# Gated-slot attention: sums by ScalarE, the output turn inside the v projection, the running sum one step sooner

### What does this kernel compute?

```python
q, k, v = heads(x @ Wq), heads(x @ Wk), heads(x @ Wv)
s = clip(heads(x @ Ws), -32, 32)
z = cumlogsumexp(s, axis=time)
# both scans decay their state by exp(z[t-1] - z[t]) and add with weight p = exp(s - z)
ok = scan_k(q * 64**-0.5, k, p)          # (slots) per token
pv = softmax(ok, axis=-1)                # the slot softmax
o  = scan_v(pv, v, p)                    # (128) per token
g  = x @ Wg
o  = o * rsqrt(mean(o**2, axis=-1) + 1e-5) * g_norm_weight
out = (o * g * sigmoid(g)) @ Wo
```

### What was edited?

Four things are moved. The exponentials of the slot softmax become four, one for each head, with the negated maximum as bias, and ScalarE accumulates their sums; the subtraction and the sum of VectorE go. The squares become four in the same way, and VectorE's sum of them goes; VectorE's gating waits for the squares. TensorE turns the outputs between the two halves of the v projection instead of ahead of it. GpSimd adds E of step H+1 to the running sum at the end of step H instead of at the start of step H+1. In ScalarE's program the exponentials come ahead of the copy of the turned outputs, and the split of the running sum comes after the tanh of the gate.

```diff
 # TensorE, step
                 last.then_inc(c["p_ok"], 1)
+                if nxt:
+                    project(H + 1, n, "v", group_next, chunks=(0,))
                 if prev:
                     turn_o(H - 1, n)
                 if nxt:
-                    project(H + 1, n, "v", group_next)
+                    project(H + 1, n, "v", group_next, chunks=(1,))
                     project(H + 1, n, "g", group_next)
 # ScalarE, step
+                act.wait_ge(c["max_out"], done(H))
+                act.wait_ge(c["w_out"], done(H - 2))
+                act.wait_ge(c["sum_sq"], done(H - 2))
+                for h in range(GH):
+                    last = nc.scalar.activation(prob[:, b, h, :], okv[:, b, h, :], ACT.Exp, bias=okmax[:, b, h:h + 1],
+                                                accum_out=esq[:, b, 0, h:h + 1])
+                last.then_inc(c["exp_out"], 1)
                 if prev:
                     o_high(H - 1, n)
-                act.wait_ge(c["e_add"], done(H))
-                nc.scalar.copy(esum_hi[:, b, :], esum[:, b, :]).then_inc(c["esum_hi"], 1)
-                act.wait_ge(c["sub_out"], done(H))
-                act.wait_ge(c["w_out"], done(H - 2))
-                act.wait_ge(c["sum_out"], done(H - 2))
-                nc.scalar.activation(prob[:, b, :, :], okv[:, b, :, :], ACT.Exp).then_inc(c["exp_out"], 1)
...
                 if nxt:
                     tanh_g(H + 1, n)
+                act.wait_ge(c["e_add"], done(H))
+                nc.scalar.copy(esum_hi[:, b, :], esum[:, b, :]).then_inc(c["esum_hi"], 1)
+                if nxt:
                     e_turned(H + 1, n)
                     qk_turned(H + 1, n)
                 act.wait_ge(c["p_o"], done(H))
-                act.wait_ge(c["ss_out"], done(H - 1))
-                nc.scalar.activation(pairs(sq[:]), ps_os, ACT.Square, scale=DV ** -0.5).then_inc(c["sq_out"], 1)
+                act.wait_ge(c["ms_eps"], done(H - 2))
+                for h in range(GH):
+                    last = nc.scalar.activation(sq[:, h, :], ps_o(h), ACT.Square, scale=DV ** -0.5,
+                                                accum_out=ms[:, b, 0, h:h + 1])
+                last.then_inc(c["ss_out"], 1)
 # VectorE, o_gate
-                dve.wait_ge(c["p_o"], done(G))
+                dve.wait_ge(c["ss_out"], done(G))
 # VectorE, step
-                nc.vector.tensor_reduce(okmax[:, b, :], okv[:, b, :, :], AX, ALU.max).then_inc(c["max_out"], 1)
-                dve.wait_ge(c["max_out"], done(H))
-                nc.vector.tensor_tensor(okv[:, b, :, :], okv[:, b, :, :],
-                                        okmax[:, b, :].unsqueeze(2).broadcast_to([P, GH, M]), ALU.subtract)\
-                    .then_inc(c["sub_out"], 1)
+                nc.vector.tensor_reduce(okmax[:, b, :], okv[:, b, :, :], AX, ALU.max, negate=True)\
+                    .then_inc(c["max_out"], 1)
...
-                dve.wait_ge(c["sum_sq"], done(H - 2))
-                nc.vector.tensor_reduce(esq[:, b, 0, :], prob[:, b, :, :], AX, ALU.add).then_inc(c["sum_out"], 1)
...
-                dve.wait_ge(c["sq_out"], done(H))
-                nc.vector.tensor_reduce(ms[:, b, 0, :], sq[:], AX, ALU.add).then_inc(c["ss_out"], 1)
 # GpSimd: the addition to esum becomes sum_e(H, b, first), which waits for p_z and e_out as before; step 0's is
 # done ahead of the loop
-                pool.wait_ge(c["sum_out"], done(H))
+                pool.wait_ge(c["exp_out"], done(H))
...
+                if nxt:
+                    sum_e(H + 1, 1 - b, next_first)
                 pool.wait_ge(c["sum_eps"], done(H))
                 pool.wait_ge(c["ss_out"], done(H))
```

More of the change, by code:

```diff
@@ L276, in abc_stage @@
                  "p_bt", "p_y", "p_o", "qk_out", "qt_out", "et_out", "e_out", "v_out", "th_out", "ot_hi", "exp_out",
-                 "wt_out", "sq_out", "rz_out", "at_out", "clip_out", "ot_lo", "ok_out", "max_out", "sub_out",
-                 "s_add", "sum_out", "w_out", "gate_out", "bt_out", "y_add", "ss_out", "r_add", "o_out", "og_out",
+                 "wt_out", "rz_out", "at_out", "clip_out", "ot_lo", "ok_out", "max_out",
+                 "s_add", "w_out", "gate_out", "bt_out", "y_add", "ss_out", "r_add", "o_out", "og_out",
                  "e_add", "sum_sq", "sum_eps", "ms_eps", "ms_pow", "e_lo", "esum_hi", "esum_lo",
@@ L486, in _ @@
             prime(act, *(c[n] for n in ("qk_out", "qt_out", "et_out", "e_out", "v_out", "th_out", "ot_hi", "exp_out",
-                                        "wt_out", "sq_out", "esum_hi")))
+                                        "wt_out", "ss_out", "esum_hi")))
             def high(part, g):
@@ L594, in _ @@
         def _(dve):
-            prime(dve, *(c[n] for n in ("rz_out", "at_out", "clip_out", "ot_lo", "ok_out", "max_out", "sub_out",
-                                        "s_add", "sum_out", "w_out", "gate_out", "bt_out", "y_add",
-                                        "ss_out", "r_add", "o_out", "og_out", "out_stat", "out_aggr", "out_norm")))
+            prime(dve, *(c[n] for n in ("rz_out", "at_out", "clip_out", "ot_lo", "ok_out", "max_out",
+                                        "s_add", "w_out", "gate_out", "bt_out", "y_add", "r_add", "o_out", "og_out", "out_stat", "out_aggr", "out_norm")))
             def clip(H):
@@ L815, in bias_out, with sum_e @@
                 nc.gpsimd.tensor_tensor(X[:, tile, :], X[:, tile, :], f_bias[:], ALU.add)
-            def step(H, b, tile_after_next, first=False, split_for=None, nxt=True, tile_two=None, tile_three=None):
+            def sum_e(H, b, first):
                 pool.wait_ge(c["p_z"], done(H))
@@ L825, in step @@
                         .then_inc(c["e_add"], 1)
+            def step(H, b, tile_after_next, next_first=False, split_for=None, nxt=True, tile_two=None, tile_three=None):
                 if nxt:
@@ L867, in _ @@
             e_low(0, 0)
+            sum_e(0, 0, True)
             for g in range(NG):
@@ L870, in _ @@
                 more = g < NG - 1
-                step(H0, 0, 1, first=True)
-                step(H0 + 1, 1, CH + 1, first=True)
+                step(H0, 0, 1, next_first=True)
+                step(H0 + 1, 1, CH + 1)
                 if more:
@@ L883, in _ @@
                      tile_two=None if more else CH - 2, tile_three=None if more else 2 * CH - 3)
-                step(H0 + STEPS - 1, 1, CH if more else None, nxt=more, tile_two=None if more else 2 * CH - 2,
+                step(H0 + STEPS - 1, 1, CH if more else None, next_first=True, nxt=more, tile_two=None if more else 2 * CH - 2,
                      tile_three=None if more else CH - 2)
```

### What does the profiler show before the change?

The page is one execution under the profiler, slowest core; times in us unless marked ns, Lnnn a source line. Parts: engine busy times, 40 slices in busy tenths (PEclk is TensorE's granted clock), DMA queues, the critical chain, the costliest instruction groups (busy, mean ns, idle before and its releaser), DMA issues. The chain is left out here.

```text
span 1905.2 us, 40298 instructions
## 1 busy us (share of the span) xinstructions
PE 1726.0 (91%) x14904; PEld 1454.4 (76%) x14905; DVE 1313.6 (69%) x2649; ACT 793.6 (42%) x1961; POOL 814.4 (43%) x1082
## 2 busy tenths in 40 slices
PE   5999999999999999998479999999999967959994
PEld 3888878887888878887357888888888755848883
DVE  6777777777877778888767666666667646825554
ACT  3443444344434343433235555555555532213332
POOL 3333444334434354444362342433344324737772
PEclk9999999999999999999589999999999977979997
DMA  3100000000491000000030010010000024376756
GB/s 98 51 0 0 0 23 28 0 0 1 183 244 1 0 1 1 0 0 0 1 117 1 2 46 2 1 46 2 1 2 2 2 69 194 121 215 204 205 168 254
DMA packets 72005, 108.87 MB, mean 57 GB/s; under 512 B 24096, under 2 KB 52640, under 8 KB 70976
## 3 DMA queue, kind: packets, MB, share of 16 engines
q1 hardware_dynamic: 61552, 77.59, 14.1%
q0 software_dynamic: 9168, 25.31, 3.6%
q10 hardware_dynamic: 1152, 4.19, 0.6%
HBM read 62.37 MB, written 44.96 MB: 56 GB/s over the span
## 5 line engine op out<-in xcount | busy, mean ns | idle before, releaser
L851 POOL TENSOR_TENSOR a_ms<-a_ms,a_esq 128x4 f32<-128x4 f32 x64 | 14.3, 224 | 388.9 <-DVE a_ms L738 388.9
L1351 ACT ACTIVATE b_prob<-b_sc,b_nmax 128x128 f32<-128x128 f32 x256 | 99.8, 391 | 143.0 <-DVE b_nmax L1442 143.0
L1825 POOL DMA_INDIRECT ys<-rows_yb,dest x127 | 122.2, 962 | 66.3 <-ACT rows_yb L2122 36.4
L1437 DVE SCALAR_TENSOR_TENSOR b_sc<-b_ps_s,window_mask 128x512 f32<-128x512 f32 x64 | 44.2, 691 | 121.7 <-PE b_ps_s L1230 121.7
L1204 PE MATMUL b_ps_u<-xh,b_w_hi 128*128 128x512 f32 x256 | 113.4, 443 | 2.9 <-DVE b_rope L1429 2.0
L607 DVE RECIPROCAL a_rz<-a_ps_sz 128x256 f32<-128x256 f32 x64 | 112.4, 1757 | 3.2 <-PE a_ps_sz L350 3.2
L566 ACT ACTIVATE a_sq<-a_ps_og 128x512 f32<-128x512 f32 x64 | 38.2, 598 | 176.4 <-PE a_ps_og L461 161.0
L798 POOL TENSOR_TENSOR a_E_lo<-a_E,a_E_hi 128x256 fp32r<-128x256 f32 x64 | 64.0, 1000 | 109.4 <-ACT a_E L507 109.4
L1529 POOL TENSOR_TENSOR b_Q<-b_rope 128x512 f32<-128x512 f32 x32 | 41.2, 1289 | 161.6 <-DVE b_rope L1429 161.6
L1204 PE MATMUL b_ps_u<-xl,b_w_hi 128*128 128x512 f32 x256 | 101.6, 397 | 0.0
L1204 PE MATMUL b_ps_u<-xh,b_w_lo 128*128 128x512 f32 x256 | 101.2, 395 | 0.0
(11 more groups left out here) (352 smaller groups left out, 6041.3 us busy)
## 6 DMA issues: line engine op xcount, KB each, us to landing
xs<-a_zeros SPq DMA_DIRECT2D x32, 528.0 KB, 12.7
xn_all<-xs SPq DMA_DIRECT2D x32, 528.0 KB
wgu_all<-wgu SPq DMA_DIRECT2D x4, 2048.0 KB, 13.7
b_w_raw<-Wb SPq DMA_DIRECT2D x12, 512.0 KB, 4.9
wgu_all<-ys SPq DMA_DIRECT2D x8, 512.0 KB, 12.3
wgu_all<-ys ACTq DMA_DIRECT2D x8, 512.0 KB, 12.8
X<-x SPq DMA_DIRECT2D x2, 1024.0 KB, 7.0
a_w_raw<-Wv SPq DMA_DIRECT2D x4, 512.0 KB, 6.3
```

Source lines behind the costliest of these rows:

```text
L1351: last = nc.scalar.activation(prob[:, n % 2, h, :], sc[:, h % 2, h // 2, :], ACT.Exp, bias=nmax[:, at:at + 1], accum_out=den[:, n % 2, 0, ...
L1825: pool.indirect_dma_start(ys, bass.IndirectOffsetOnAxis(ap=dest[:, i % HOMES, j:j + 1], axis=0), yb[:, i % YR, j // 2, j % 2, :], None).th ...
```

### How long did it take before?

| | before |
|---|---|
| median of 3 runs | 1906.16 us |
| the profiled execution's own time | 1907.03 us |
| its span in the profile | 1905.2 us |
| TensorE busy | 1726.0 us, 91% |
| VectorE busy | 1313.6 us, 69% |
| ScalarE busy | 793.6 us, 42% |
| GpSimd busy | 814.4 us, 43% |
| from 280 to 480 us: TensorE, VectorE, ScalarE, GpSimd busy | 192.36, 150.53, 81.50, 77.64 us of 200 |
| mean granted TensorE clock | 0.959 of full |

### What did the forecast say?

TensorE sets the pace, 64 steps of about 13.49 us. Filling the turn's wait alone gives about 1880 from 1906 us; a longer chain to w adds about 10 us against before: 1916 us, between 1895 and 1936.

### Faster or slower?

Change in run time: -0.92%.

The changed kernel takes 1891.12 us (median of 4 runs, 1889.27 to 1892.96) beside 1907.59 us for the kernel before (median of 4); the ratio of the means is 0.9908, 95% interval 0.9882 to 0.9933. It is faster by about 16 us, 0.9%; 1916 us had been forecast, in a range of 1895 to 1936.

A forecast was written before the change was run, and what follows sets the result against it.

The forecast's parts named there:

- The turn: Output turn on TensorE: half the v projection ahead of it fills the wait for o, about 0.43 us a step.
- The gain at the turn comes back as a wait for w: Chain from finished output to w: 0.08 + 0.34 - 0.28, about +0.15 us a step against before, 64 times about +10 us.
- The normalisation of o: Link between squares and slot softmax: not among the two links said to change, so no term in the sum.
- where it is not late: Earlier running sum: said only to free GpSimd at places where GpSimd is not late; no gain counted for it.
- The squares with their sums: Squares and sums of the finished output: four of 128 columns, estimated 1.4 us (1.66 at most) against 1.32 before.
- The softmax link: End of the maximum to start of w: four exponentials of 64 columns, estimated 1.45 us against 1.11 before.
- The product w: Slot softmax's weights, which TensorE transposes: ready 0.28 us before TensorE takes them up; no change in their own duration counted.
- A late w: TensorE's transpose of w: coming 0.43 us sooner, it would find w 0.15 us late even before the links lengthen.

### Why was the prediction wrong?

**The main cause.** The change made the kernel faster because TensorE no longer waits for the normalised output at the output turn: 26.3 us in 61 waits became 4.9 us in 2, and a steady step went from 13.50 to 13.14 us, in which TensorE has no idle time left that the trace shows. Over the 48 steps away from the group boundaries that is 18.0 us. Two parts do this, each alone: half of the v projection ahead of the turn fills the wait (1885.8 us when only the turn was moved), and the running sum a step sooner makes the output ready about 0.4 us earlier (1884.5 us when only that was moved). Together they cannot win the same wait twice, and the third part, the sums on ScalarE, gave part of it back at the group boundaries: 1891.1 us.

**The turn: right.** The forecast took 0.43 us a step from filling the wait; the steady step fell by 0.36 us, to a pace set by TensorE alone (before, TensorE was busy for 13.15 of 13.52 us of one step).

**"The gain at the turn comes back as a wait for w": the step that failed.** The forecast held that the chain from the finished output to the weights w would become longer by 0.08 us (squares) and 0.34 us (softmax), with 0.28 us of slack to take it up, so that each step would be about 0.15 us longer than before.

- *The normalisation of o was taken as fixed, and the earlier running sum as a help to GpSimd "where it is not late".* It was worth 0.42 us on the chain: the normalisation fell from 1.11 to 0.69 us in the mean of the stage, because GpSimd's addition to the running sum no longer runs beside it. This term was put at nothing without a reason, and the trace of before held it: over its 64 steps the same instruction took 0.69 us at the least and 1.53 at the most, with a median of 1.14.
- *The squares with their sums were estimated at 1.4 us* from exponentials of 128 columns with accumulated sums; they took 1.14 us, 0.18 less than before, not 0.08 more. Here only the size was off: an activation with its accumulator read came every 0.25 us, not every 0.39.
- *The softmax link was estimated at 1.45 us* and took 1.50 us, 0.39 more than before: right.
- *The product w was taken as fixed* and fell from 0.58 to 0.42 us in the step shown. This is not the running sum's doing: w took 0.61 us when only that was moved, and 0.43 with the sums on ScalarE alone. In the step of before GpSimd's casts of x ran beside w (from 411.76 to 412.69 us); in the changed kernel they end at 405.03, ahead of it. That they are the cause is argued, not tested.
- *A late w was charged to TensorE in full.* With only the turn moved, w's weight load waited in 63 steps, but the matmul behind it in only 4, and the step stayed at 13.14 us. A load can come somewhat late because TensorE is still busy with the matmuls ahead: in the step of before the load began at 412.71 us and its matmul 0.23 us after it (the line below), and with only the turn moved the matmul came 0.10 us after the load. With the running sum put back into the changed kernel the load was 0.2 to 0.4 us late, and the step rose by 0.10 us. This term is a matter of 0.1 to 0.2 us a step.

```profile
412.94 0.38 PE L421 MATMUL a_ps_t<-square_consts,a_w 128*128 128x128 f32 x2
```

With the measured sizes of squares, softmax link, normalisation and w, the forecast's own sum is, as an estimate, -0.18 + 0.39 - 0.42 - 0.16 - 0.28 = -0.65 us a step. This is more than the 0.37 us for which TensorE had been idle, so w no longer sets the pace: it was ready 0.16 us ahead of its weight load. Even without the normalisation's 0.42 us the sum is -0.23, a shorter step and not a longer one. The changed kernel with the running sum put back bears that out: its steady step was 13.24 us, 0.26 less than before, and it took 1895.2 us, not 1916.

**What the forecast did not see: time given back at group boundaries.** There GpSimd and VectorE each form the low part of some of the next group's weights. The squares now come with their sums, so GpSimd is done with the root for the output's norm sooner and begins its low part of the v weights at 239.69 us, before VectorE has what it needs for its own of the g weights (240.07). VectorE's then takes 3.0 us instead of 1.2, TensorE waits up to 3.6 us for the masked attention behind it, and its granted clock is 0.50 of full for about 6 us after that wait. With GpSimd made to follow VectorE there, the clock stayed at 1.00 and the changed kernel took 1881.7 us. All three kernels that had the sums on ScalarE and the old order showed this wait of 3.6 us; the two that moved only the turn or only the running sum did not. The boundaries also flatter these two: of the 23 us by which the stage became shorter with the turn alone, 8.2 us lie in the fifteen steps around the boundaries, where the clock stayed at 1.00 and not, as before, at about 0.5 for 3 us; with the running sum alone it is 4.5 of 23.7 us.

**How the two engines meet.** A VectorE instruction with two SBUF inputs was held up when a GpSimd instruction that reads SBUF had begun first: the normalisation ended 0.55 us after the addition did, and the low part of the weights, begun at 240.10 us, ended at 243.11, 1.08 us after GpSimd's end at 242.03. Both are 0.14 us less than the instruction takes undisturbed (0.69 and 1.22 us): nearly the whole of it was still to be done. A GpSimd write without a read in the place of the addition left the normalisation at 0.69 us, and the kernel at 1885.7 us. The Trainium skill, on its page "SBUF — State Buffer", section "Who interferes with whom", states this: a VectorE instruction with two SBUF inputs contends with a GpSimd instruction that reads SBUF, not with one that only writes it, and issue order decides who blocks. By these numbers the trace agrees.

A small difference is left: the steady step is 13.07 us with the running sum alone and 13.14 us with the turn between the halves, with no wait in either. The trace shows where 0.05 us of it lie. From the start of the slot scores' matmuls (L408) to the first of the g projection are 2.50 us with the running sum alone and 2.55 us in the changed kernel. In the first, one matmul of the v projection follows work of another kind,

```profile
413.96 0.48 PE L333 MATMUL a_ps_av<-a_w_hi,a_xc_hi 128*128 128x512 f32 x1
```

in the changed kernel two do:

```profile
402.73 0.50 PE L333 MATMUL a_ps_av<-a_w_hi,a_xc_hi 128*128 128x512 f32 x1
...
403.89 0.47 PE L333 MATMUL a_ps_av<-a_w_hi,a_xc_hi 128*128 128x512 f32 x1
```

The ones behind them take 0.39 us. Why the first takes longer stays open.

### What carries over to other kernels?

Look at the spread of an instruction's duration, not only at its mean: one that takes 0.69 us at the least and 1.14 in the median may be meeting another engine, as it did here, and moving that other engine's work may be worth as much as shortening the chain. Where two parts of a change remove the same wait, measure each alone; here each alone (1885.8 and 1884.5 us) beat the whole (1891.1). And when a chain is shortened, look at the rare steps too: an engine may now come first where it used to come second, and a long wait of TensorE may cost clock as well.

### What had not been expected of the hardware

- The same two instructions cost 1.23 and 3.20 us (VectorE and GpSimd) when VectorE began 0.23 us sooner, and 3.01 and 2.34 us when GpSimd began 0.41 us sooner: the one that starts second pays.
- A square of 128 columns read from PSUM with its sum came every 0.25 us, and an exponential of 64 columns from SBUF with a bias and a sum every 0.33 to 0.35 us: half the width took longer. (They differ in source, function and bias as well.)
- A weight load that idled for 0.17 us for its data cost the step nothing that could be measured: 13.14 us, as where it did not idle.
- After a wait of 3.61 us TensorE's granted clock was 0.50 of full for about 6 us; in the run in which it waited for 1.79 and 1.19 us with work between, it stayed at 1.00. The kernel before waited less (1.29 and 1.48 us) and did fall to about 0.5.
